# fp32 score tiles, a float32r mixture and the mask added by VectorE in a gated cross-attention kernel

## The chip, the cores and the metric

The kernel runs on one core of a Trainium2 chip. The metric is device microseconds for one execution; three runs of the kernel before gave a median of 1770.36 us (1759.2 to 1777.83). The core has five engines, each with its own in-order queue of instructions: TensorE (PE in the profile; its weight loads are shown apart as PEld), VectorE (DVE), ScalarE (ACT), GpSimd (POOL) and SyncE (SP), which here only starts DMA transfers. Engines wait for each other by semaphores.

## The reference

There are 16 sequences of 256 channels by 2048 positions. Per sequence (all sums in fp32):

```python
def xattn(x, cond):                       # x is layer-normed, 8 heads of 32 channels
    q, k, v = Wq @ x + bq, Wk @ cond + bk, Wv @ cond + bv      # 256x256 weights
    k, v = pad(k, 8, 7), pad(v, 8, 7)     # along positions
    # position t attends to the 16 keys t-8 .. t+7
    dots = einsum('bhdt,bhdtw->bhtw', qh, k_win) * hd ** -0.5
    out = einsum('bhtw,bhdtw->bhdt', softmax(dots), v_win)
    return Wo @ out + bo

def ffn(x):                               # flat: one token per channel row, H = 2048
    scores = softmax(flat @ router_weight.T + router_bias)     # 64 experts
    w_dense, w_sum = the 8 largest scores, in place, and their sum
    return flat * w_sum + w_dense @ expert_bias                # 64 x 2048

x = x + tanh(g_xattn) * xattn(layernorm(x), ctx)
x = x + tanh(g_ffn) * ffn(layernorm(x))
```

## The kernel before

Channels lie on the 128 partitions in two groups (g = 0, 1), positions along the free axis. A sequence b is cut into 4 chunks of 512 positions. One call `step(b, c)` of each engine's program is called a **pass** here: c = 0 to 3, so there are 64 passes; the steady part is a loop over pairs of sequences, and the first and last sequences are written out ahead of it and behind it. All engines walk the same passes, and each has its own hand-written order of work inside one. Offsets make it a pipeline: in pass c the scores and softmax belong to chunk c, attend, output projection and residual to chunk c - 1, queries to c + 1, values and keys (from the context) to c + 1 and c + 2, row transposes to c - 1 and c - 2. Names with `live(b, c, off)` say which.

**Projections** (L1137) are products of a 256x256 weight with 512 columns in three float32r pairs: high x high, high x low, low x high, where a value's low part is the value less its rounded high part. ScalarE writes the high parts (`context_high` c_hi L616, `x_high` x_hi L632, `attention_high` att_hi L602) and GpSimd the low ones (`context_low` c_lo L477, `x_low` x_lo L483, `attention_low` att_lo L472). `centre` (L624) puts LN1, the layer norm of x, on the queries' input.

**Scores.** A chunk has 4 units (u = 0 to 3) of 4 heads by 8 blocks of 32 queries against 48 keys. TensorE first lays the additive mask, 384 bf16 columns, into a bank of PSUM by a matmul with the identity (L1191), then adds 96 fp16 matmuls of 32x32x48 (L1197): keys and queries are held as pairs of fp16, high and low, and three of the four products are summed. `queries_low` (L867) and `keys_low` (L874) on VectorE make the low halves. There are two score banks, ps_s; unit u + 2 waits until the bank of unit u has been read.

**Softmax.** VectorE takes the negated maximum out of the bank (`largest` L896), then adds it while it moves the scores to SBUF (`shift` L902), which frees the bank (`sh_rdy`). ScalarE takes the exponential (`exponent` L636), VectorE sums (`total` L907) and inverts (`invert` L911), GpSimd multiplies (`normalise` L496), ScalarE writes the fp16 high half (`high` L642), GpSimd the low half (`low` L503), VectorE transposes (`turn` L917), and TensorE multiplies with the values (`attend` L1161).

**Banks ps_j.** The projections of values, keys and output share two banks, one for each g. ScalarE's `output_bias(g)` (L661) empties a bank for `values(g)`, and the reads of keys and values empty it for the next.

**Second half.** x1, the residual sum, is transposed (`rows`, L1178), the router's eight fp32 matmuls of 64 columns (L1237) run in every pass, and once a sequence, in pass c = 1, VectorE works out the eight weights (`router_logits`, `router_weights`), and in the passes c = 2 and 3 `mixture` (L1215) multiplies the 64 experts, a ones row below them, in fp32: four matmuls of 512 columns a pass. `finish` (L930) adds the result. The layer norms' 1/sqrt is a chain of small VectorE operations (`inverse_root`, L785 to L793), once for x (nt_in, rs_in) and once for x1.

## Time and profile before

| | |
|---|---|
| median of 3 runs | 1770.36 us (1759.2 to 1777.83) |
| profiled execution, its own time | 1767.75 us |
| its span, mean granted clock of TensorE | 1765.8 us, 0.966 |
| TensorE matmul (PE), busy | 1584.4 us (90%) |
| TensorE weight load (PEld) | 1248.9 us (71%) |
| VectorE (DVE) | 1446.9 us (82%) |
| ScalarE (ACT) | 1202.0 us (68%) |
| GpSimd (POOL) | 1134.9 us (64%) |
| DMA, mean share of 16 engines; HBM traffic | 42%; 96 GB/s |

Busy times of matmuls overlap a little with their neighbours in a timeline, because matmuls are pipelined; the distance from one start to the next is what one holds the engine. One fp32 matmul of 512 columns appears as two records, a float32r one as one. Shares over the whole span are means over passes that differ, so the rows below take the steady part, twelve sequences of it, and single passes.

### The profile page before, as it was taken

Reading aid. Unit: us, or ns where it says so; the run is one execution under the profiler, and the core shown is the slowest. Engines: PE = TensorE matmul, PEld = TensorE weight load, DVE = VectorE, ACT = ScalarE, POOL = GpSimd, SP = SyncE. Lnnn points to the kernel's source line nnn. Section 1 sums busy time; section 2 is a strip of 40 time slices with the busy share of each in tenths; the row PEclk is TensorE's granted clock in tenths of the full one; section 3 lists DMA queues with packets and bytes.
Section 4 is the critical chain, followed back from the end, with each engine's and each line's share of the span. In section 5 each row is a group of like instructions: output and inputs, shape, how many; then the busy total and the mean of one; then the engine's idle time right before and its main releaser. Section 6 shows DMA issues by size and latency. Waiting matters only on the chain.

```text
span 1765.8 us, 85313 instructions
## 1 busy us (share of the span) xinstructions
PE 1584.4 (90%) x36324; PEld 1248.9 (71%) x36324; DVE 1446.9 (82%) x3185; ACT 1202.0 (68%) x1996; POOL 1134.9 (64%) x1108
## 2 busy tenths in 40 slices
PE   2899999999899998999989999899989999999986
PEld 1677777777677777677767777777777777777763
DVE  4588888888789887889877887797888888898763
ACT  3677777677677767667666775676767777776752
POOL 2477766676666766666666765666756676775751
PEclk9899999999999999899999998898999999999996
DMA  6344444444534444444544534345444345433331
GB/s 203 100 122 123 105 134 118 120 129 134 148 94 142 122 107 132 120 122 115 143 109 126 147 93 135 91 127 146 101 135 122 95 142 145 121 83 118 64 76 72
DMA packets 365592, 211.26 MB, mean 120 GB/s; under 512 B 294480, under 2 KB 295504, under 8 KB 361040
## 3 DMA queue, kind: packets, MB, share of 16 engines
q1 hardware_dynamic: 365200, 205.61, 42.1%
q8 instruction: 298, 4.88, 1.2%
q14 instruction: 94, 0.77, 0.1%
HBM read 136.35 MB, written 33.55 MB: 96 GB/s over the span
## 4 chain that ended last, share of the span: by engine, by line
PE 64%; DVE 22%; issue 10%; ACT 2%; POOL 1%; SPq 0%; DMA 0%; DVEq 0%; POOLq 0%; ACTq 0%
PE ps_j L1137 24%; PE ps_s L1197 12%; PE ps_a L1161 7%; PE ps_s L1137 6%; PE ps_a L1215 6%; PE ps_r L1237 5%; DVE prob_t L917 2%; PE ps_s L1191 2%; DVE nt_in L789 2%; PE ps_t L1178 2%; DVE kv_win L874 2%; DVE p_sum L907 1%; DVE st_in L797 1%; DVE neg_max L896 1%; DVE score L902 1%
## 5 line engine op out<-in xcount | busy, mean ns | idle before, releaser
L1197 PE MATMUL ps_s<-kv_win,q_pair 32*32 32x48 f16 x24576 | 259.6, 185 | 65.4 <-issue 64.2
L1197 PEld LDWEIGHTS ps_s<-kv_win,q_pair 32*32 32x32 f16 x24576 | 221.1, 89 | 135.1 <-issue 133.5
L503 POOL TENSOR_TENSOR prob<-score,prob 128x384 f16<-128x384 f32 x256 | 262.4, 1034 | 64.9 <-ACT prob L642 64.8
L896 DVE TENSOR_REDUCE neg_max<-ps_s 128x8 f32<-128x384 f32 x256 | 140.4, 549 | 181.5 <-PE ps_s L1197 181.0
L496 POOL TENSOR_TENSOR score<-score,p_inv 128x384 f32<-128x384 f32 x256 | 212.8, 831 | 74.8 <-DVE p_inv L911 74.3
L1161 PEld LDWEIGHTS ps_a<-prob_t,v_diag 128*128 128x128 f16 x6528 | 201.6, 97 | 54.6 <-issue 33.1
L1161 PE MATMUL ps_a<-prob_t,v_diag 128*128 128x64 f16 (+1 forms) x6528 | 211.3, 190 | 30.3 <-DVE prob_t L917 14.6
L491 POOL TENSOR_TENSOR x<-x,x_res 128x512 f32<-128x512 f32 x128 | 163.5, 1277 | 84.1 <-ACT x L661 83.3
L472 POOL TENSOR_TENSOR att_lo<-att,att_hi 128x512 fp32r<-128x512 f32 x128 | 163.0, 1278 | 82.5 <-ACT att_hi L602 82.5
L661 ACT ACTIVATE x<-ps_j,bo_col 128x512 f32<-128x512 f32 x128 | 87.5, 683 | 184.6 <-PE ps_j L1137 184.6
L917 DVE STREAM_TRANSPOSE prob_t<-prob 128x512 f32<-128x512 f32 x256 | 179.7, 702 | 30.6 <-issue 17.6
L483 POOL TENSOR_TENSOR x_lo<-x_in,x_hi 128x1024 fp32r<-128x1024 f32 x64 | 160.0, 2499 | 64.2 <-ACT x_hi L632 64.2
L1137 PE MATMUL ps_j<-c_hi,wkv_hi 128*128 128x512 f32 x512 | 175.1, 424 | 24.3 <-POOL c_lo L477 22.4
L642 ACT ACTIVATE prob<-score 128x384 f16<-128x384 f32 x256 | 157.0, 632 | 21.2 <-DVE prob_t L917 18.7
L477 POOL TENSOR_TENSOR c_lo<-c_in,c_hi 128x1024 fp32r<-128x1024 f32 x64 | 151.2, 2362 | 21.1 <-ACT c_hi L616 21.1
L580 ACT ACTIVATE kv_win<-ps_j,kv_bias 128x512 f16<-128x512 f32 x128 | 108.2, 846 | 80.8 <-PE ps_j L1137 80.8
L636 ACT ACTIVATE score<-score,e_scale 128x384 f32<-128x384 f32 x256 | 154.0, 601 | 13.6 <-DVE score L902 13.4
L1137 PE MATMUL ps_j<-c_hi,wkv_lo 128*128 128x512 f32 x512 | 162.6, 399 | 0.0
L1137 PE MATMUL ps_j<-c_lo,wkv_hi 128*128 128x512 f32 x512 | 161.4, 397 | 0.0
L1215 PE MATMUL ps_a<-ex,wd_t 65*128 65x512 f32 x256 | 147.1, 684 | 1.9 <-issue 0.7
L572 ACT ACTIVATE kv_win<-ps_j,kv_bias 128x512 f16<-128x512 f32 x128 | 107.4, 839 | 59.8 <-PE ps_j L1137 54.1
L459 POOL TENSOR_TENSOR pool_pad<-ident 128x1 f32<-128x1 f32 x64 | 12.4, 193 | 208.2 <-DVE kv_win L874 208.2
(153 smaller groups left out, 3758.2 us busy)
## 6 DMA issues: line engine op xcount, KB each, us to landing
v_diag<-v_turn SPq DMA_DIRECT2D x512, 68.0 KB
c_in<-ctx_dram SPq DMA_DIRECT2D x64, 512.0 KB, 4.4
x_in<-x_dram SPq DMA_DIRECT2D x64, 512.0 KB, 6.2
x_res<-x_dram SPq DMA_DIRECT2D x64, 512.0 KB, 5.0
out_dram<-x SPq DMA_DIRECT2D x32, 1024.0 KB, 4.7
c_sq<-ctx_dram SPq DMA_DIRECT2D x60, 512.0 KB, 5.3
x<-ctx_dram SPq DMA_DIRECT2D x4, 512.0 KB, 7.0
wr<-wrT_dram SPq DMA_DIRECT2D x1, 512.0 KB, 11.0
```

The costliest lines, as they stand in the source:

```text
L472: pool.tensor_tensor(att_lo[:, g], att[:, g], att_hi[:, g], ALU.subtract).then_inc(al_rdy[g], 1)
L483: pool.tensor_tensor(x_lo[:], x_in[:, :, cols(ch)], x_hi[:], ALU.subtract).then_inc(xl_rdy, 1)
L491: pool.tensor_tensor(rows, rows, x_res[:, g], ALU.add).then_inc(x1_rdy[g], 1)
L496: pool.tensor_tensor(score[:, u], score[:, u], p_inv[:, u, :].unsqueeze(2).to_broadcast([P, HALF, KEYS]), ALU.mult).then_inc(pm_rdy, 1)
L503: pool.tensor_tensor(part(prob[:, u % 2], 1)[:, :, 0:KEYS], score[:, u], part(prob[:, u % 2], 0)[:, :, 0:KEYS], ALU.subtract).then_inc(pl_ ...
L642: act.activation(part(prob[:, u % 2], 0)[:, :, 0:KEYS], score[:, u], ACT.Copy).then_inc(ph_rdy, 1)
L896: dve.tensor_reduce(neg_max[:, u], scores_of(u), AX, ALU.max, negate=True).then_inc(mx_rdy, 1)
L917: dve.transpose(prob_t[:, u // 2, (u % 2) * CHUNK:(u % 2 + 1) * CHUNK], prob[:, u % 2].rearrange("p n k -> p (n k)")).then_inc(pt_rdy, 1)
L1137: ins = pe.matmul(dst[:], w[:, i, o], v[:, i], start=(n == 0), stop=(n == 2 * G + 1))
L1161: ins = pe.matmul(ps_a[g][:, q0:q1], part(v_diag[:, g, j], kv), part(prob_t[:, g, lo:hi], kp), start=(j == 0 and n == 0), stop=(j == NB), ...
L1197: ins = pe.matmul(s[head(h), n * KEYS:(n + 1) * KEYS], part(q_pair[head(h), g, at:at + SUB], kq), part(kv_win[c % 2][head(h), 0, g, at:at ...
L1215: pe.matmul(ps_a[j % 2][:], wd_t[:, g], ex[:, cols(j)], start=True, stop=True).then_inc(mix_mm, 1)
```

## The change

Six things change.

1. **Scores in fp32.** Keys and queries are stored dense, as fp32, by ScalarE alone. `queries_low` and `keys_low` go. A unit is 32 fp32 matmuls. Keys and queries are no longer scaled (only the values are, which stay fp16 pairs), so the scale of the exponent is a constant.
2. **The mask.** TensorE puts only two columns of it beside the scores, with the start flag; `masked` on VectorE adds the mask while it moves the scores to SBUF, which now frees the bank (`mk_rdy`). `largest` and `shift` then read the SBUF tile.
3. **The mixture** in float32r: the weights' rows [high; low] against [experts high; experts high], and [weights; ones' weight] against the experts' low part and ones. The router's work grows by two stages, and two more transposes make the weights' columns.
4. **Start.** The keys' weights need no scale; the work for the first queries (`first_statistics`, `first_queries`) moves behind the first pass; GpSimd splits the experts.
5. **Halo.** GpSimd's copy of the edge columns between two key windows moves from the head of a pass to its end.
6. **The order** of every engine is written anew.

```diff
-            dve.tensor_reduce(neg_max[:, u], scores_of(u), AX, ALU.max, negate=True).then_inc(mx_rdy, 1)
+        def masked(u):
+            need(dve, s_mm, done(UNITS, b, c, 0, u))
+            need(dve, pl_rdy, done(UNITS, b, c, 0, u - SCORE_SLOTS))
+            dve.tensor_tensor(score[:, u], scores_of(u), mask[:], ALU.add).then_inc(mk_rdy, 1)
+            dve.tensor_reduce(neg_max[:, u], score[:, u], AX, ALU.max, negate=True).then_inc(mx_rdy, 1)
...
-            dve.tensor_tensor(score[:, u], scores_of(u), neg_max[:, u, :].unsqueeze(2).to_broadcast([P, HALF, KEYS]),
+            dve.tensor_tensor(score[:, u], score[:, u], neg_max[:, u, :].unsqueeze(2).to_broadcast([P, HALF, KEYS]),
                               ALU.add).then_inc(sh_rdy, 1)
...
-                need(pe, sh_rdy, done(UNITS, b, c, 0, u - 2))
+                need(pe, mk_rdy, done(UNITS, b, c, 0, u - 2))
-            pe.matmul(s[:, 0:HALF * KEYS], ident_b[:], mask[:].rearrange("p n k -> p (n k)"),
+            pe.matmul(s[:, HALF * KEYS:HALF * KEYS + 2], ident_b[:], mask[:, 0, 0:2],
                       start=True, stop=False, skip_group_check=True)
             for n in range(HALF):
-                for kq, kk in ((0, 0), (0, 1), (1, 0)):
-                    for h in range(HPG):
-                        ins = pe.matmul(s[head(h), n * KEYS:(n + 1) * KEYS],
-                                        part(q_pair[head(h), g, at:at + SUB], kq),
-                                        part(kv_win[c % 2][head(h), 0, g, at:at + KEYS], kk),
+                for h in range(HPG):
+                    ins = pe.matmul(s[head(h), n * KEYS:(n + 1) * KEYS], q_col[head(h), g, at:at + SUB],
+                                    kv_win[c % 2][head(h), 0, g, at:at + KEYS],
...
-            act.activation(part(q_pair[:, g], 0), ps_s[g][:], ACT.Identity,
+            act.activation(q_col[:, g], ps_s[g][:], ACT.Identity,
-            act.activation(part(kv_win[(c + off) % 2][:, 0, g, OWN], 0), ps_j[g][:], ACT.Identity,
-                           bias=kv_bias[parity(c, off, par)][:, 0, g:g + 1]).then_inc(kh_rdy[g], 1)
+            act.activation(kv_win[(c + off) % 2][:, 0, g, OWN], ps_j[g][:], ACT.Identity,
+                           bias=bias_kv[:, 0, g:g + 1]).then_inc(kh_rdy[g], 1)
...
-            pe.matmul(ps_a[j % 2][:], wd_t[:, g], ex[:, cols(j)], start=True, stop=True).then_inc(mix_mm, 1)
+            pe.matmul(ps_a[j % 2][:], wd_both[:, g], ex_hi[:, cols(j)], start=True, stop=False)
+            pe.matmul(ps_a[j % 2][:], wd_one[:, g], ex_lo[:, cols(j)], start=False, stop=True).then_inc(mix_mm, 1)
...
-        dve.scalar_tensor_tensor(wkv_lo[:], wkv_raw[:], kv_scale[q][:], wkv_hi[:],
+        dve.scalar_tensor_tensor(wkv_lo[:, 1], wkv_raw[:, 1], v_scale[q][:], wkv_hi[:, 1],
...
+        def experts_split():
+            pool.tensor_copy(ex_hi[:], staged).then_inc(ex_rdy, 1)
+            pool.tensor_tensor(ex_lo[0:E], staged[0:E], ex_hi[0:E], ALU.subtract).then_inc(ex_rdy, 1)
```

The router's new operations, at the end of `router_weights`:

```diff
+            dve.tensor_copy(wd_cat[:, :, 0:E], wd[:, :, 0:E]).then_inc(small, 1)
+        if stage == 6:
+            dve.tensor_tensor(wd_cat[:, :, E:2 * E], wd[:, :, 0:E], wd_cat[:, :, 0:E], ALU.subtract).then_inc(wd_rdy, 1)
+            dve.tensor_copy(wd_cat[:, :, 2 * E:3 * E + 1], wd[:]).then_inc(small, 1)
+        if stage == 7:
+            dve.tensor_tensor(wd_cat[:, :, 3 * E + 1:3 * E + 2], wd[:, :, E:E + 1], wd_cat[:, :, 3 * E:3 * E + 1],
+                              ALU.subtract).then_inc(wd_rdy, 1)
```

TensorE's order in a pass was: attend(0), rows(1), attend(1), scores(0), router (c = 1), scores(1), mixture(0), mixture(1), output(0), scores(2), mixture(2), output(1), mixture(3), scores(3), values(1), rows(0), values(0), queries(1), keys(1), queries(0), keys(0). It is now: attend(0), queries(1) of the same chunk, rows(1), scores(0), attend(1), router, scores(1), scores(2), mixture(0), mixture(1), output(0), output(1), scores(3), mixture(2), values(0), values(1), mixture(3), queries(0) of the next chunk, rows(0), keys(0), keys(1). On VectorE `turn(2)` and `turn(3)` of a chunk both open the next pass, and the chain of the root of x1 stands at the end of pass c = 0, ahead of them; `ln1` (pass c = 3) stands between shift(0) and total(0), and `finish(0)` (c = 2, 3) behind shift(1).

**VectorE, softmax in pass c = 0 of the loop.** The lines are largest L896, shift L902, total L907 and invert L911; rows L293 (L292 after) are register work. Before:

```order
L902 TENSOR_TENSOR score<-ps_s,neg_max 128x384
L293 REGISTER_ALU
L896 TENSOR_REDUCE neg_max<-ps_s 128x8
L293 REGISTER_ALU
L902 TENSOR_TENSOR score<-ps_s,neg_max 128x384
L907 TENSOR_REDUCE p_sum<-score 128x8
L293 REGISTER_ALU
L896 TENSOR_REDUCE neg_max<-ps_s 128x8
L911 RECIPROCAL p_inv<-p_sum 128x8
L293 REGISTER_ALU
L902 TENSOR_TENSOR score<-ps_s,neg_max 128x384
L907 TENSOR_REDUCE p_sum<-score 128x8
```

In the kernel after, masked is L887, largest L892, shift L897, total L902 and invert L906. The same place, from shift(0):

```order
L897 TENSOR_TENSOR score<-score,neg_max 128x384
L902 TENSOR_REDUCE p_sum<-score 128x8
L292 REGISTER_ALU x2
L887 TENSOR_TENSOR score<-ps_s,mask 128x384
L892 TENSOR_REDUCE neg_max<-score 128x8
L906 RECIPROCAL p_inv<-p_sum 128x8
L897 TENSOR_TENSOR score<-score,neg_max 128x384
L292 REGISTER_ALU
L887 TENSOR_TENSOR score<-ps_s,mask 128x384
L892 TENSOR_REDUCE neg_max<-score 128x8
L897 TENSOR_TENSOR score<-score,neg_max 128x384
L902 TENSOR_REDUCE p_sum<-score 128x8
```

Before, shift(1) to shift(3) each stood behind a total or a largest alone and read the bank; now each masked stands in the queue ahead of largest and shift of its unit, and masked(2) behind shift(1).

**GpSimd, the head of pass c = 0.** Before, from the halo (L459 to L465):

```order
L459 TENSOR_TENSOR pool_pad<-ident 128x1
L461 COPY kv_win<-kv_win 128x4x24
L465 COPY kv_win<-kv_win 128x4x8
L472 TENSOR_TENSOR att_lo<-att,att_hi 128x512 x2
L293 REGISTER_ALU
L477 TENSOR_TENSOR c_lo<-c_in,c_hi 128x1024
L483 TENSOR_TENSOR x_lo<-x_in,x_hi 128x1024
L293 REGISTER_ALU
L491 TENSOR_TENSOR x_1<-x_1,x_res 128x512
L293 ISA
L496 TENSOR_TENSOR score<-score,p_inv 128x384
L491 TENSOR_TENSOR x_1<-x_1,x_res 128x512
```

After (c_lo L479, att_lo L474, normalise L498, x_lo L485, low L505, residual L493):

```order
L479 TENSOR_TENSOR c_lo<-c_in,c_hi 128x1024
L474 TENSOR_TENSOR att_lo<-att,att_hi 128x512 x2
L292 ISA
L498 TENSOR_TENSOR score<-score,p_inv 128x384
L292 REGISTER_ALU
L485 TENSOR_TENSOR x_lo<-x_in,x_hi 128x1024
L505 TENSOR_TENSOR prob<-score,prob 128x8x48
L292 REGISTER_ALU
L498 TENSOR_TENSOR score<-score,p_inv 128x384
L292 REGISTER_ALU
L493 TENSOR_TENSOR x_1<-x_1,x_res 128x512 x2
```

x_lo stood ahead of normalise(0) (L496 before) and of both residuals; it now stands between normalise(0) and low(0).

**ScalarE, from centre in pass c = 0.** Before (exponent L636, context_square L650, output_bias L661, high L642, values_high L580):

```order
L632 ACTIVATE x_hi<-x_in 128x1024
L293 REGISTER_ALU
L636 ACTIVATE score<-score,e_scale 128x384
L293 ISA
L650 ACTIVATE c_sq,sq<-c_sq 128x1024
L661 ACTIVATE x_1<-ps_j,bo_col 128x512
L293 REGISTER_ALU
L636 ACTIVATE score<-score,e_scale 128x384
L661 ACTIVATE x_1<-ps_j,bo_col 128x512
L293 REGISTER_ALU
L636 ACTIVATE score<-score,e_scale 128x384
L293 REGISTER_ALU
```

After (exponent L651, centre L639, x_high L647, output_bias L676, high L657), from exponent(0):

```order
L651 ACTIVATE score<-score 128x384
L292 ISA
L639 ACTIVATE x_in<-x_in,neg_mean_in 128x512 x2
L292 ISA
L647 ACTIVATE x_hi<-x_in 128x1024
L292 REGISTER_ALU
L651 ACTIVATE score<-score 128x384
L292 REGISTER_ALU
L651 ACTIVATE score<-score 128x384
L676 ACTIVATE x_1<-ps_j,bo_col 128x512
L292 REGISTER_ALU
L657 ACTIVATE prob<-score 128x8x48
```

exponent(0) moved ahead of centre and x_high, and output_bias(0), which stood behind exponent(0), now stands behind exponent(2).

## Rows read from the trace of the kernel before

**Rows 1.** Stretches: start:end, length; busy us (instructions) of PE, PEld, DVE, ACT, POOL; clock; DMA.

```profile
278.81:1549.75 1270.94, 1175.46 (x27217) 928.89 (x27217) 1086.53 (x2377) 895.63 (x1488) 843.58 (x816) 0.97 0.45 123
805.04:830.61 25.57, 22.43 (x565) 18.29 (x565) 23.78 (x63) 19.32 (x36) 17.61 (x17) 1.00 0.42 106
830.61:857.56 26.95, 25.63 (x573) 19.78 (x572) 22.75 (x41) 19.10 (x30) 17.50 (x17) 1.00 0.44 116
857.56:886.40 28.84, 25.55 (x571) 19.57 (x571) 25.93 (x54) 19.44 (x31) 17.30 (x17) 1.00 0.48 141
886.40:912.08 25.68, 22.34 (x563) 18.19 (x563) 18.57 (x43) 17.34 (x28) 17.47 (x17) 1.00 0.47 124
```

**Rows 2.** TensorE's waits, 278.81 to 1549.75: us in total, times, longest.

```profile
PE ps_s L1197 <- issue: 50.8, 61, 3.2
PE ps_s L1191 <- DVE score L902: 19.3, 12, 1.6
```

**Rows 3.** Timeline of TensorE, pass c = 2: start, duration, instruction.

```profile
952.23 0.63 PE L1137 MATMUL ps_j<-att_lo,wo_hi 128*128 128x512 f32 x2
952.70 0.34 PE L1191 MATMUL ps_s<-mask,ident_b 128*128 128x384 bf16 x1
952.96 0.93 PE L1197 MATMUL ps_s<-kv_win,q_pair 32*32 32x48 f16 x96
953.83 1.13 PE L1215 MATMUL ps_a<-ex,wd_t 65*128 65x512 f32 x2
...
956.21 1.03 PE L1215 MATMUL ps_a<-ex,wd_t 65*128 65x512 f32 x2
957.07 0.33 PE L1191 MATMUL ps_s<-mask,ident_b 128*128 128x384 bf16 x1
```

**Rows 4.** The same timeline a little earlier: the router's matmuls.

```profile
946.53 2.00 PE L1237 MATMUL ps_r<-wr,x_t 128*128 128x64 f32 x16
948.36 0.33 PE L1191 MATMUL ps_s<-mask,ident_b 128*128 128x384 bf16 x1
```

**Rows 5.** VectorE's groups: busy us, mean ns of one; idle before.

```profile
L902 DVE TENSOR_TENSOR score<-ps_s,neg_max 128x384 f32<-128x384 f32 x256 | 139.6, 545 | 4.1
L907 DVE TENSOR_REDUCE p_sum<-score 128x8 f32<-128x384 f32 x256 | 138.2, 540 | 2.7 <-ACT score L636 2.4
...
L874 DVE SCALAR_TENSOR_TENSOR kv_win<-ps_j,kv_bias,kv_win 128x512 f16<-128x512 f32 x128 | 100.4, 784 | 14.3 <-ACT kv_win L572 13.8
...
L867 DVE SCALAR_TENSOR_TENSOR q_pair<-ps_s,bq_col,q_pair 128x512 f16<-128x512 f32 x128 | 96.3, 810 | 0.0
...
L911 DVE RECIPROCAL p_inv<-p_sum 128x8 f32<-128x8 f32 x256 | 46.5, 182 | 0.1
```

**Rows 6.** Timeline of VectorE, ends of LN1's root chain.

```profile
648.90 2.27 DVE L789 TENSOR_TENSOR nt_in<-rs_in 128x2 f32<-128x2 f32 x1
...
651.59 0.16 DVE L789 TENSOR_TENSOR nt_in<-rs_in 128x2 f32<-128x2 f32 x1
```

**Rows 7.** Timeline of GpSimd in the same stretch.

```profile
648.81 2.34 POOL L477 TENSOR_TENSOR c_lo<-c_in,c_hi 128x1024 fp32r<-128x1024 f32 x1
```

**Rows 8.** GpSimd's groups: busy us, mean ns of one; idle before.

```profile
L496 POOL TENSOR_TENSOR score<-score,p_inv 128x384 f32<-128x384 f32 x256 | 212.8, 831 | 74.8 <-DVE p_inv L911 74.3
...
L483 POOL TENSOR_TENSOR x_lo<-x_in,x_hi 128x1024 fp32r<-128x1024 f32 x64 | 160.0, 2499 | 64.2 <-ACT x_hi L632 64.2
```

**Rows 9.** ScalarE's groups: busy us, mean ns of one; idle before.

```profile
L636 ACT ACTIVATE score<-score,e_scale 128x384 f32<-128x384 f32 x256 | 154.0, 601 | 13.6 <-DVE score L902 13.4
...
L661 ACT ACTIVATE x<-ps_j,bo_col 128x512 f32<-128x512 f32 x128 | 87.5, 683 | 184.6 <-PE ps_j L1137 184.6
L624 ACT ACTIVATE x_in<-x_in,neg_mean_in 128x512 f32<-128x512 f32 x128 | 84.7, 709 | 66.5 <-DVE rs_in L793 66.5
...
L632 ACT ACTIVATE x_hi<-x_in 128x1024 fp32r<-128x1024 f32 x64 | 67.7, 1057 | 2.0
```

**Rows 10.** Timeline of TensorE: the first projection.

```profile
34.44 1.19 PE L1137 MATMUL ps_j<-c_hi,wkv_hi 128*128 128x512 f32 x2 [17.99 <-POOL c_lo L477]
```

502 lines of the change are left out of this document (241 added, 261 removed).

## The prediction

> **What bounds the kernel now.** I read the trace from the coarse to the fine. First the stretch in the steady loop that holds twelve sequences, 278.81 to 1549.75 us [rows 1]: 1270.94 / 12 = 105.9 us per sequence, in which TensorE is busy 1175.46 / 12 = 98.0 us, VectorE 90.5, ScalarE 74.6 and GpSimd 70.3. TensorE has 92% of the time, so it is the bound, but VectorE is close behind. The four passes of one sequence, in the same group, take 25.57, 26.95, 28.84 and 25.68 us (c = 1, 2, 3, 0). TensorE has nearly the same work in each (22 or 25 us, the larger where the mixture is). VectorE has not: 18.57 us in the plain pass c = 0, and 23.78, 22.75 and 25.93 in the others, 16.8 us more in all. What TensorE waits for [rows 2] is small: 50.8 us of the stretch is "issue", time in the score matmuls for which no engine is the cause, and 19.3 us are waits for VectorE to free a score bank.
>
> **The change part by part.** *TensorE.* From one start to the next [rows 3], a mask matmul holds it 952.96 - 952.70 = 0.26 us, the 96 fp16 score matmuls of a unit 953.83 - 952.96 = 0.87, a pair of float32r projections 0.47, one fp32 mixture (two records) 957.07 - 956.21 = 0.86. The mask of 384 columns becomes one of 2. A matmul that narrow is not among the small ones there, so I bound it: not below nothing, not above 0.26; the columns are most of it, and I take 0.11. That is 0.15 x 256 = 38 us. The mixture becomes two float32r matmuls, 0.47 instead of 0.86: 0.39 x 128 = 50 us. The scores become 32 fp32 matmuls, which the trace shows as two records each, 64 instead of 96. Bounds: at today's spacing 64 x 0.87 / 96 = 0.58 us a unit; by the router, the nearest fp32 row with small tiles, 16 records take 948.36 - 946.53 = 1.83 us [rows 4], 0.114 each one after the other, four heads side by side 64 x 0.114 / 4 = 1.83. Between them I take the column rate of the fp32 mixture: 0.43 us a record of 512 columns is 0.040 for 48, so two records x 8 blocks = 0.65, and 0.1 to start: 0.75, 0.12 x 256 = 31 us less. It lies near the low end because a record's weights here are a 32x32 tile and not 128x128. Two more transposes per sequence cost about 0.25 x 16 = 4 us. TensorE's book falls by 38 + 50 + 31 - 4 = 115 us, and if half of "issue" goes with a third fewer score records, by 30 more.
>
> The Trainium skill ("FP8 and Floating Point Precision", TensorE Precision Notes) has true fp32 as 4 passes through the array. The mixture row agrees (0.86 against 0.47 / 2 for one float32r pass, 3.7 times); by that rule alone scores would go from 3 to 4 passes and cost 0.87 x 4 / 3 = 1.16 us, an estimate, so 74 us more and not 31 less. That would fill waiting time first and give about 1775.
>
> *VectorE.* Gone per sequence are the query and key corrections, 8 x 0.810 + 8 x 0.784 = 12.8 us; new are 16 mask additions, for which the row that also reads a score bank and one SBUF tile stands at 0.545 [rows 5]: 8.7 us. Half the weight correction goes (about 1 us), the router's split adds four operations (about 1.5 us, 0 to 4). Net 3.6 us less, if the shift still cost 0.545. But it will not. The shift now has both inputs in SBUF (score and neg_max); before, one was in PSUM. What such operations do in this kernel is seen on two-element ones [rows 6]: nt = rs x rs takes 0.16 us at 651.59 but 2.27 at 648.90. GpSimd's c_lo was running, 648.81 for 2.34 [rows 7]: both end at 651.15 to 651.17. So a VectorE operation with two SBUF inputs stands until GpSimd's current one ends. The plain shift and the reductions do not show this (0.545 and 0.540 on the mean, 16 a sequence).
>
> The Trainium skill ("SBUF — State Buffer", Who interferes with whom) says the same: with two SBUF inputs VectorE and a reading GpSimd instruction exclude each other, and the later one blocks. The trace agrees.
>
> What one shift waits is bounded by 0 and a whole x_lo, 2.50 us [rows 8]. Where each falls follows from the new order. Take pass c = 0 and count from the end of exponent(0). VectorE does total(0) 0.54, masked(1) 0.55, largest(1) 0.55, reciprocal 0.18: at 1.82 GpSimd's normalise(0) is released, but shift(1) follows at once and has the port, so normalise(0) runs from 2.37 to 3.20. ScalarE has meanwhile done centre (2 x 0.71) and x_high (1.06), so GpSimd goes straight into x_low, 3.20 to 5.70. VectorE does masked(2) and largest(2) and reaches shift(2) at 3.47: it stands 2.2 us. It ends at 6.25. Queued behind it are total(1), total(2) and masked(3). Waiting for it is exponent(2), 0.60, and behind that, in ScalarE's new order, output_bias(0), 0.68 [rows 9], which frees the bank that values(0) on TensorE needs: 7.6. Before, output_bias(0) stood behind exponent(0) alone. From there TensorE runs values(0), values(1), queries(0), rows and both keys, five projections of 3 x 0.47 and 0.5 = 7.5: 15.1. Then the next pass starts, and ScalarE needs keys_high, high(3), the copies, square, c_hi, query, attention and exponent(0), 13 instructions at the mean of pass c = 0 (17.34 / 28 = 0.62 [rows 1]), 8.1. The loop closes at 23.2, with the releases 23.4 us.
>
> TensorE's own work in that pass is 22.3 - 4 x 0.27 = 21.2 (mask and scores), so it now waits 2.2 us a pass, and its gains end in that wait. The issue time lies there too and is worth nothing more. The other passes carry 16.8 us more VectorE work. Part falls into waits for exponent(0) and for banks; LN1, the LN root ahead of the last two turns, and finish(0) lie in the chain. I take two thirds on the path: 11.1. So a sequence is 4 x 23.4 + 11.1 = 104.7, against 105.9: 1.2 less, over 15 sequences 18 us.
>
> *Start.* The first projection waits 17.99 us until 34.44 for c_lo [rows 10]; the c_hi from which it is made stands on ScalarE behind LN1 of the queries. Now c_hi stands behind V's scaled weights and could come some 14 us earlier. LN1 then stands behind it, and the first score matmul has queries and x_low in front: I take 13 us less. Not more than 18; and 8 if GpSimd's split of the experts, two operations over 2048 columns in front of its pass 0 (three x_lo, 7.5 us), delays it.
>
> *Nothing.* Dense fp32 evictions of keys and queries shorten ScalarE, which has 30 us of idle a sequence. The halo's move and SP's queue, in order the same in the loop, hide behind TensorE's two projections before scores(0); uncovered they would cost about 1 us a pass. Earlier release of score banks is worth at most 19 us, and is in the loop above.
>
> Sum: 1765.8 - 18 - 13 = 1735 span. The execution was 1767.75, 2 more than its span, and the median 2.6 above it; against that stand some 4 us for cheaper mixtures in the tail. Forecast **1735 us**.
>
> **The rivals.** *TensorE stays the bound.* If x_low does not catch shift(2), say because x_high is late, the loop is 23.4 - 2.2 = 21.2, TensorE's own work. A sequence is 4 x 21.2 + 11.1 = 95.9, so 1765.8 - 150 - 13 = 1603, with the tail **1610**. For it speaks that TensorE had 92%; against it, that GpSimd is busy two thirds of the time, so a shift rarely finds it idle.
>
> *Slower: the LN chains lie on the path.* The root of x1 now stands ahead of the last two prob transposes, for which attend(1) waits, and LN1 stands inside the softmax, ahead of total(0). Both have many dependent operations with two SBUF inputs, and one already lost 2.1 us to c_lo. If none of the 16.8 us is hidden, a sequence is 4 x 23.4 + 16.8 = 110.4: 1765.8 + 68 - 13 = **1820**. It is slower than now by 1% from 108 us a sequence, so from 14.4 of the 16.8 us. Against it: before, TensorE waited little in those passes [rows 2].
>
> **How the numbers follow.** Shift waits take the gain, 0.50, own range 1690 to 1785; TensorE stays the bound, 0.25, 1590 to 1670; slower, 0.25, 1780 to 1860. The 8-in-10 range leaves out the outer parts of the last two: 1605 to 1830. About 1% is what a measurement of this kernel tells from no change; faster means under 1752, slower over 1788. Faster: all of the second and 0.32 of the first, 0.57. Same: 0.16 of the first and 0.04 of the third, 0.20. Slower: 0.23.
>
> **What would show it.** Right: the shift's mean near 1 us, shift(2) about 2.5 and ending with x_lo; TensorE idle some 2 us a pass before values(0), put down to output_bias; mask additions at 0.55; a score unit at 0.75; mixtures at 0.47; passes c = 0 near 23.4; the first projection near 20 us. Wrong: shifts at 0.55, or values(0) ready when TensorE comes; a unit above 1.2 us, which would make TensorE the bound from the other side; passes c = 1 and 3 over 29 us.

## The result and the profile after

The changed kernel takes 1848.99 us (median of 10 runs, 1832.39 to 1866.67) and the kernel before, run beside it, 1758.69 us. The ratio is 1.0469, with a 95% interval of 1.0413 to 1.0524: 4.7% slower. The forecast was 1735 us, and the range ended at 1830.

| | before | after |
|---|---|---|
| profiled execution, its own time | 1767.75 us | 1854.44 us |
| span, mean granted clock | 1765.8, 0.966 | 1852.6, 0.912 |
| PE busy | 1584.4 (90%) | 1551.0 (84%) |
| DVE busy | 1446.9 (82%) | 1534.3 (83%) |
| ACT busy | 1202.0 (68%) | 1146.3 (62%) |
| POOL busy | 1134.9 (64%) | 1188.4 (64%) |

The stretches of the trace after, with the columns of [rows 1]: the twelve sequences, one each of the passes c = 1, 2, 3 and 0, and one more pass c = 1.

```profile
290.43:1624.41 1333.98, 1155.53 (x21097) 973.88 (x21097) 1144.72 (x2413) 854.85 (x1501) 880.60 (x817) 0.92 0.44 117
850.27:885.26 34.99, 26.91 (x436) 22.95 (x437) 30.61 (x78) 18.06 (x36) 18.71 (x18) 0.81 0.36 98
885.26:911.57 26.31, 24.93 (x448) 20.82 (x447) 22.05 (x40) 17.88 (x31) 18.51 (x17) 0.93 0.41 97
911.57:944.67 33.10, 25.73 (x444) 21.11 (x443) 25.10 (x54) 19.15 (x33) 19.77 (x22) 0.90 0.49 151
944.67:967.85 23.18, 21.17 (x434) 17.88 (x435) 18.29 (x31) 16.10 (x27) 15.99 (x13) 1.00 0.38 88
1194.24:1220.61 26.37, 21.35 (x437) 18.03 (x437) 25.20 (x70) 18.25 (x37) 17.51 (x18) 1.00 0.43 106
```

The answer to the first of [rows 1] is 1333.98 / 12 = 111.2 us per sequence, where it was 105.9. TensorE is busy less (1155.53 us, 1175.46 before), although part of its work now runs at half rate: its column of the granted clock says 0.92 for the stretch, 0.81 for the pass c = 1 of 34.99 us, and 1.00 for another pass c = 1, which takes 26.37. Means over the twelve sequences, from one start of attend(0) to the next (us):

| pass | before | after | forecast |
|---|---|---|---|
| c = 0 | 24.7 | 24.05 | 23.4 |
| c = 1 | 25.4 | 31.6 | } 81.3 together |
| c = 2 | 27.1 | 25.3 | } |
| c = 3 | 28.7 | 30.2 | } |
| sequence | 105.9 | 111.2 | 104.7 |

So the loss is in c = 1 (6.2 us) and c = 3 (1.5). In c = 1 it is uneven: nine of the twelve passes have a long wait ahead of attend(1) and take 30.5 to 35.0 us, the other three 26.4 to 27.3. In c = 3 it lies in the five passes that end a round of the loop (33.4 us on the mean, 29.8 before); the other seven take 27.9, as before. The passes c = 0 that follow a round's end take 24.2, 26.6 before, the other seven 23.9, 23.3 before: what c = 3 loses and c = 0 gains on the mean lies at the round's end. What TensorE waits for in the twelve sequences, the answer to [rows 2] (us in total, times, longest):

```profile
PE ps_j L1133 <- ACT x L676: 65.2, 44, 3.5
PE ps_a L1157 <- DVE prob_t L912: 43.6, 21, 4.5
PE ps_a L1157 <- issue: 29.5, 11, 5.2
```

Of [rows 2] the wait for a score bank is gone from the stretch, and the "issue" of the score matmuls is 16.3 us, 50.8 before. The wait of values for output_bias is new. The wait of attend for the turns of the probabilities was there before, as the third line of the view of [rows 2]:

```profile
PE ps_a L1161 <- DVE prob_t L917: 12.9, 17, 2.3
```

It was some 0.6 us ahead of attend(1) in every pass c = 1, and is about 4.4 us in nine of the twelve now. The 29.5 us of "issue" (8.8 before) are no part of it: they stand in passes c = 3, 18.9 us of them at the five ends of a round.

VectorE's groups that answer to [rows 5]: the shift (L897) and the mask addition (L887).

```profile
L897 DVE TENSOR_TENSOR score<-score,neg_max 128x384 f32<-128x384 f32 x256 | 278.8, 1089 | 3.9
...
L887 DVE TENSOR_TENSOR score<-ps_s,mask 128x384 f32<-128x384 f32 x256 | 139.1, 544 | 66.1 <-PE ps_s L1192 64.5 <-issue 1.2
```

The addition costs what the forecast took for it (0.545). The shift, 545 ns in [rows 5], takes 1089.

**Pass c = 1.** The timeline of all engines there (start, duration, instruction):

```profile
853.31 0.16 DVE L807 SCALAR_TENSOR_TENSOR rs_x<-nt_x,rs_x 128x2 f32<-128x2 f32 x1
...
853.73 2.35 POOL L479 TENSOR_TENSOR c_lo<-c_in,c_hi 128x1024 fp32r<-128x1024 f32 x1 [1.21 <-ACT c_hi L631]
...
853.90 2.20 DVE L807 SCALAR_TENSOR_TENSOR rs_x<-nt_x,rs_x 128x2 f32<-128x2 f32 x1
...
856.04 1.26 POOL L474 TENSOR_TENSOR att_lo<-att,att_hi 128x512 fp32r<-128x512 f32 x1
856.13 1.18 DVE L803 TENSOR_TENSOR nt_x<-rs_x 128x2 f32<-128x2 f32 x1
...
857.63 1.30 DVE L912 STREAM_TRANSPOSE prob_t<-prob 128x512 f32<-128x512 f32 x2
...
858.99 2.75 PE L1157 MATMUL ps_a<-prob_t,v_diag 128*128 128x32 f16 x51 [4.37 <-DVE prob_t L912]
...
862.00 3.65 PE L1234 MATMUL ps_r<-wr,x_t 128*128 128x64 f32 x16
...
865.59 1.50 PE L1192 MATMUL ps_s<-kv_win,q_col 32*32 32x48 f32 x64
```

VectorE is in the chain of the root of x1, which stands ahead of the turns. One step of it (two-element operands, 0.16 us at 853.31, ahead of c_lo) takes 2.20 us beside GpSimd's c_lo, and a second 1.18 beside att_lo. So the turns come at 857.63, and attend(1) starts after a wait of 4.37 us. What follows runs at half rate: the granted clock is 0.50 from 858.99 to 868.31, the router's records take 3.65 us, 2.00 in [rows 4], and those of a score unit 1.50, 0.88 elsewhere.

**Pass c = 3.** There x_lo and shift(2) meet, as the forecast had them meet in c = 0:

```profile
927.29 2.35 POOL L485 TENSOR_TENSOR x_lo<-x_in,x_hi 128x1024 fp32r<-128x1024 f32 x1 [0.55 <-ACT x_hi L647]
...
927.80 2.26 DVE L897 TENSOR_TENSOR score<-score,neg_max 128x384 f32<-128x384 f32 x1
...
930.10 0.52 ACT L651 ACTIVATE score<-score 128x384 f32<-128x384 f32 x1 [2.47 <-DVE score L897]
...
930.53 0.67 ACT L676 ACTIVATE x<-ps_j,bo_col 128x512 f32<-128x512 f32 x1
...
931.34 1.19 PE L1133 MATMUL ps_j<-c_hi,wkv_hi 128*128 128x512 f32 x2 [3.21 <-ACT x L676]
...
932.33 1.05 PE L1133 MATMUL ps_j<-c_hi,wkv_lo 128*128 128x512 f32 x2
```

shift(2) stands until x_lo ends at 929.64. Behind it come exponent(2), output_bias(0) and, 3.21 us late, values(0), whose first pair then takes 932.33 - 931.34 = 0.99 us instead of 0.47. This pass also ends a round, and has 2.86 us of "issue" ahead of the next attend(0).

### The profile page after: what moved, and what is told of

It reads as the page before. It is cut to its first block, busy times and chain, and to the rows that moved or that the text cites. A ratio compares the mean times of both kernels' runs of the same rounds, so it can differ in the third digit from the quotient of the medians.

```text
span 1852.6 us, 69180 instructions
## 1 busy us (share of the span) xinstructions
PE 1551.0 (84%) x28162; PEld 1302.8 (70%) x28162; DVE 1534.3 (83%) x3226; ACT 1146.3 (62%) x2009; POOL 1188.4 (64%) x1110
## 4 chain that ended last, share of the span: by engine, by line
PE 32%; DVE 30%; issue 18%; POOL 13%; ACT 5%; DMA 1%; DVEq 0%; ACTq 0%; POOLq 0%; SPq 0%
PE ps_j L1133 11%; PE ps_a L1157 6%; DVE score L887 4%; PE ps_s L1133 4%; PE ps_r L1234 4%; DVE score L897 3%; POOL score L498 3%; PE ps_s L1192 3%; DVE neg_max L892 3%; POOL x L493 2%; DVE prob_t L912 2%; POOL x_lo L485 2%; POOL att_lo L474 2%; POOL prob L505 2%; DVE p_sum L902 2%
## 5 line engine op out<-in xcount | busy, mean ns | idle before, releaser
L505 POOL TENSOR_TENSOR prob<-score,prob 128x384 f16<-128x384 f32 x256 | 266.6, 1042 | 142.3 <-ACT prob L657 141.9
L498 POOL TENSOR_TENSOR score<-score,p_inv 128x384 f32<-128x384 f32 x256 | 238.1, 930 | 178.8 <-DVE p_inv L906 178.7
L651 ACT ACTIVATE score<-score 128x384 f32<-128x384 f32 x256 | 132.2, 517 | 244.1 <-DVE score L897 243.4
L897 DVE TENSOR_TENSOR score<-score,neg_max 128x384 f32<-128x384 f32 x256 | 278.8, 1089 | 3.9
L1192 PE MATMUL ps_s<-kv_win,q_col 32*32 32x48 f32 x16384 | 250.3, 211 | 17.7 <-issue 17.4
L474 POOL TENSOR_TENSOR att_lo<-att,att_hi 128x512 fp32r<-128x512 f32 x128 | 168.4, 1324 | 142.6 <-ACT att_hi L617 142.5
L1192 PEld LDWEIGHTS ps_s<-kv_win,q_col 32*32 32x32 f32 x16384 | 211.8, 111 | 32.5 <-issue 20.3
L479 POOL TENSOR_TENSOR c_lo<-c_in,c_hi 128x1024 fp32r<-128x1024 f32 x64 | 151.8, 2372 | 114.1 <-ACT c_hi L631 114.0
L1133 PEld LDWEIGHTS ps_j<-c_hi,wkv_hi 128*128 128x128 f32 x512 | 95.0, 206 | 181.5 <-issue 108.9
L657 ACT ACTIVATE prob<-score 128x384 f16<-128x384 f32 x256 | 162.8, 636 | 52.9 <-POOL score L498 49.8
L887 DVE TENSOR_TENSOR score<-ps_s,mask 128x384 f32<-128x384 f32 x256 | 139.1, 544 | 66.1 <-PE ps_s L1192 64.5
L493 POOL TENSOR_TENSOR x<-x,x_res 128x512 f32<-128x512 f32 x128 | 176.7, 1402 | 2.7 <-ACT x L676 2.6
L902 DVE TENSOR_REDUCE p_sum<-score 128x8 f32<-128x384 f32 x256 | 138.5, 541 | 45.3 <-ACT score L651 44.8
L595 ACT ACTIVATE kv_win<-ps_j,v_bias 128x512 f16<-128x512 f32 x128 | 106.2, 842 | 97.6 <-PE ps_j L1133 97.6
L485 POOL TENSOR_TENSOR x_lo<-x_in,x_hi 128x1024 fp32r<-128x1024 f32 x64 | 157.1, 2455 | 6.8 <-ACT x_hi L647 6.8
L1234 PE MATMUL ps_r<-wr,x_t 128*128 128x64 f32 x1024 | 151.7, 310 | 4.2 <-issue 3.5
```

The source lines that it names most:

```text
L474: pool.tensor_tensor(att_lo[:, g], att[:, g], att_hi[:, g], ALU.subtract).then_inc(al_rdy[g], 1)
L485: pool.tensor_tensor(x_lo[:], x_in[:, :, cols(ch)], x_hi[:], ALU.subtract).then_inc(xl_rdy, 1)
L493: pool.tensor_tensor(rows, rows, x_res[:, g], ALU.add).then_inc(x1_rdy[g], 1)
L498: pool.tensor_tensor(score[:, u], score[:, u], p_inv[:, u, :].unsqueeze(2).to_broadcast([P, HALF, KEYS]), ALU.mult).then_inc(pm_rdy, 1)
L505: pool.tensor_tensor(part(prob[:, u % 2], 1)[:, :, 0:KEYS], score[:, u], part(prob[:, u % 2], 0)[:, :, 0:KEYS], ALU.subtract).then_inc(pl_ ...
L887: dve.tensor_tensor(score[:, u], scores_of(u), mask[:], ALU.add).then_inc(mk_rdy, 1)
```

## The experiments

Each ratio is against the kernel before on the same chip. The kernel before varied from chip to chip by about 1%, so ratios compare better than times.

**1. The chain of x1 behind the turns.** The edit, in VectorE's order:

```diff
                 if routing:
+                    need(dve, aggr2, b * (G + 1))
+                    inverse_root(root2, (b - 1) * ROOT, mv_x1, ..., ln2_rdy)
                     router_logits(b, 0)
...
                         dve.bn_aggr(mv_x1[:, g], st_x1[:, g]).then_inc(aggr2, 1)
-                    need(dve, aggr2, b * (G + 1))
-                    inverse_root(root2, (b - 1) * ROOT, mv_x1, ..., ln2_rdy)
```

(The lines taken out stood at the end of pass c = 0; here and below "..." marks what is left out.)

> Edit: of the changed kernel alone, the chain of the root of x1 (12 dependent VectorE operations) moves from the end of pass c = 0 to pass c = 1, behind shift(2) and just ahead of the router's logits that need it. In the trace of the changed kernel pass c = 1 takes 31.6 us (25.5 before), and TensorE waits there for prob_t or issue ahead of attend(1), 73.1 us in the twelve sequences, 6.1 us each. Theory 'chain ahead of the turns': the wait goes, c = 1 comes to 25 to 27 us, the whole falls by 5 us x 15 = 75 us, to about 1775. Rival 'VectorE's load': the chain costs the same wherever it stands, the wait turns up at another place of the same pass, c = 1 stays over 30 us and the time within 15 us of 1849. Rival 'shift collisions': the same as this second, since the shifts are not touched.

Measured: 1821.95 us, ratio 1.0249 (1.0167 to 1.033). The wait of attend(1) for the turns is gone (43.6 us in twelve sequences, now 2.2). The expectation counted the 29.5 us of "issue" in with it; they are in other passes, stay at 26.9 and have another cause, of which experiment 7 shows the larger part. c = 1 takes 29.0 us instead of 31.6, no more. Half of the theory stands: the chain held the turns. The rest of the gain that it expected went into a new wait. The logits stand behind the chain, and ScalarE's exponential of the logits, which values_high is queued behind, now waits for them (12.2 us in the changed kernel):

```profile
ACT lg L734 <- DVE lg L1074: 45.4, 12, 3.9
```

**2. The mask back on TensorE.** The edit undoes part 2 alone:

```diff
-                    pe.matmul(s[:, HALF * KEYS:HALF * KEYS + 2], ident_b[:], mask[:, 0, 0:2], ...)
+                    pe.matmul(s[:, 0:HALF * KEYS], ident_b[:], mask[:].rearrange("p n k -> p (n k)"), ...)
...
-                    dve.tensor_tensor(score[:, u], scores_of(u), mask[:], ALU.add).then_inc(mk_rdy, 1)
-                    dve.tensor_reduce(neg_max[:, u], score[:, u], ...)
-                    dve.tensor_tensor(score[:, u], score[:, u], neg_max..., ALU.add).then_inc(sh_rdy, 1)
+                    dve.tensor_reduce(neg_max[:, u], scores_of(u), ...)
+                    dve.tensor_tensor(score[:, u], scores_of(u), neg_max..., ALU.add).then_inc(sh_rdy, 1)
```

(TensorE waits for `sh_rdy` again where it waited for `mk_rdy`.)

> Edit: of the changed kernel alone, part 2 is undone: TensorE lays all 384 columns of the mask again, masked goes, largest and shift read PSUM, the shift frees the bank. Order, fp32 scores and mixture stay. Theory 'shift collisions': the shift falls from 1.089 us to 0.545 on the mean (139 us of VectorE time), the waits for output_bias (65.2 us in twelve sequences) fall under 20, passes c = 1 and 3 get 2 to 3 us shorter each; TensorE pays 0.15 x 16 = 2.4 us more per sequence for the mask. Together about 4 to 5 us per sequence less: 1780. Rival 'chain ahead of the turns': the wait ahead of attend(1) stays (no less than 50 us in twelve sequences), c = 1 stays over 30 us, and the time falls by less than 20 us or rises with TensorE's 2.4 us per sequence.

Measured: 1617.18 us, ratio 0.9115 (0.9052 to 0.9178). This is more than three times the gain that the theory expected, and it alone turns a loss of 4.7% into a gain of 8.85%: the rest of the change, taken together, is a gain. Its stretches: the twelve sequences, the passes c = 1, 2, 3 (the last pass of a round of the loop) and 0, and a pass c = 3 inside a round.

```profile
262.84:1411.41 1148.57, 1099.71 (x21098) 907.13 (x21097) 945.82 (x2220) 856.23 (x1501) 850.29 (x817) 0.99 0.51 135
356.38:378.83 22.45, 22.04 (x438) 18.02 (x438) 21.09 (x66) 18.39 (x37) 16.87 (x18) 1.00 0.49 125
378.83:402.41 23.58, 23.58 (x447) 19.62 (x446) 20.20 (x42) 17.87 (x31) 18.67 (x18) 1.00 0.45 106
402.41:432.15 29.74, 23.79 (x444) 19.20 (x443) 22.68 (x50) 19.25 (x33) 19.27 (x22) 0.95 0.58 175
432.15:455.28 23.13, 23.13 (x434) 19.32 (x435) 14.98 (x28) 16.10 (x26) 16.02 (x13) 0.91 0.44 109
501.31:525.64 24.33, 23.45 (x443) 19.37 (x443) 21.80 (x49) 17.78 (x31) 16.84 (x18) 1.00 0.51 145
```

Sequences take 95.7 us. Passes c = 1 and 2 are now TensorE's own work (22.04 of 22.45 us, 23.58 of 23.58) at a clock of 1.00, in the same order in which they took 31.6 and 25.3. The chain of x1 stands where it stood, ahead of the turns, and costs next to nothing there, 2.3 us of waits for the turns in the twelve sequences: VectorE has 78.8 us per sequence instead of 95.4 and reaches the chain early enough. The shift, reading PSUM again:

```profile
L895 DVE TENSOR_TENSOR score<-ps_s,neg_max 128x384 f32<-128x384 f32 x256 | 140.2, 548 | 4.0
```

**3. The wait ahead of attend(1) filled.**

```diff
+                    if g == 1 and c == 1 and seq(b - 1):
+                        need(pe, ae_rdy[g], nth(b, c, -2))
+                        for _ in range(16):
+                            pe.matmul(ps_a[g][:], wo_hi[:, 0, 0:P], wo_hi..., start=True, stop=True)
                     need(pe, pt_rdy, done(UNITS, b, c, -1, 2 * g + 1))
```

> Edit: 16 float32r matmuls of 512 columns, whose results nothing reads, are put on TensorE ahead of attend(1)'s wait in pass c = 1 (into the bank that attend(1) then overwrites); at 0.23 us each they take 3.7 us of a wait of 4.4. Nothing else changes. Theory 'clock': in passes c = 1 of 33 to 35 us the granted clock is 0.81 and the matmuls behind the wait run at half their rate, where passes of 26.4 us have 1.00; with the wait filled the clock stays near 1.00 in c = 1, that pass comes to 28 or 29 us although the wait for the turns is as long, and the time falls by about 3 x 15 = 45 us, to 1805. Rival 'the wait alone': the clock is a by-product that costs nothing on the path, c = 1 stays at 31 to 32, or grows by up to 1 us where the wait was shorter than the filling; the time stays within 15 us of 1849.

Measured: 1839.42 us, ratio 1.0373 (1.0303 to 1.0444), 1% less than the changed kernel, with intervals that overlap; the sequences of the trace say the same (110.1 us, 111.2 without the filling). c = 1 falls to 29.3 us. Its clock is 1.00 in six of the twelve passes, as here, and 0.94 in the others; in the changed kernel it was 0.76 to 0.89 in the nine passes with the long wait.

```profile
294.30:322.88 28.58, 24.99 (x454) 20.92 (x453) 24.46 (x70) 18.21 (x37) 17.59 (x18) 1.00 0.37 97
```

By the traces the mechanism holds and its size does not: of the 3 us expected 2.4 came in c = 1, and more than half of that was given back in the other passes, since ScalarE and VectorE are as late as before and TensorE waits for output_bias instead (65.2 us before the filling):

```profile
PE ps_j L1133 <- ACT x L676: 109.4, 48, 3.6
...
PE ps_a L1162 <- DVE prob_t L912: 8.0, 8, 4.7
```

So the fall of the clock takes part in the loss of c = 1, but with the late engines left as they are, about 1% at most was to be had from it in this pass, and the times alone do not tell that from nothing. The clock falls in other passes too, and there this run fills nothing.

**4. output_bias(0) ahead of exponent(2).**

```diff
                     exponent(1)
-                    exponent(2)
                 if before:
                     output_bias(0)
                 if now:
+                    exponent(2)
```

> Edit: on ScalarE output_bias(0) goes ahead of exponent(2) instead of behind it. In the changed kernel TensorE waits 65.2 us in twelve sequences for output_bias ahead of values(0). Theory 'shift(2) holds values(0)', the mechanism of the forecast: output_bias(0) no longer stands behind the exponent that waits for the shift which stands beside x_lo; that wait falls under 20 us, 4 us per sequence, and with it the clock's fall behind it in c = 3; the time falls by 40 to 60 us, to about 1800. Rival: the wait only moves on to values(1), the keys or the next pass, since the softmax is as late as before; the time stays within 15 us of 1849.

Measured: 1858.41 us, ratio 1.0487 (1.0412 to 1.0563): nothing. TensorE's waits in twelve sequences:

```profile
PE ps_a L1157 <- DVE prob_t L912: 60.7, 24, 4.5
PE ps_j L1133 <- DVE kv_win L871: 50.7, 36, 2.7
PE ps_j L1133 <- ACT x L676: 29.5, 31, 1.9
```

The wait for output_bias halves (65.2 to 29.5), and the waits for the turns and for values_low grow by more (43.6 to 60.7, 20.2 to 50.7). The rival holds: the wait only moves, and ScalarE's order is not the cause. That it merely decides which of TensorE's waits shows a late VectorE is argued here, and borne out by experiment 2.

**5. Only the collision taken away.** The negated maximum lies in the score bank, so the shift has one SBUF input:

```diff
-                    dve.tensor_reduce(neg_max[:, u], score[:, u], AX, ALU.max, negate=True).then_inc(mx_rdy, 1)
+                    dve.tensor_reduce(neg_of(u), score[:, u], AX, ALU.max, negate=True).then_inc(mx_rdy, 1)
...
-                    dve.tensor_tensor(score[:, u], score[:, u], neg_max[:, u, :].unsqueeze(2)..., ALU.add)
+                    dve.tensor_tensor(score[:, u], score[:, u], neg_of(u).unsqueeze(2)..., ALU.add)
```

(`neg_of(u)` is 8 columns of ps_s[u % 2] beside the scores, and TensorE waits for `sh_rdy` again.)

> Edit: of the changed kernel alone, the negated maximum (128x8) lies in the score bank of its unit instead of in SBUF, so the shift reads one operand from SBUF and one from PSUM; the bank is now freed by the shift, as in the kernel with the mask on TensorE. masked stays on VectorE with its 0.544 us x 256. This takes away the shift's collisions without taking away masked. Theory 'collision': the shift falls from 1.09 to about 0.55 us and the time comes near that of the kernel with the mask on TensorE (1617 us, ratio 0.912), 1640 at most, although VectorE has 139 us more work than there; TensorE saves the mask columns, 2.4 us per sequence. Rival 'load': what costs is the added masked, 8.7 us per sequence on an engine that was at 85%; then less than half of the gain of 230 us comes back and the time stays over 1730.

Measured: 1695.83 us, ratio 0.9605 (0.9541 to 0.9668).

```profile
L889 DVE TENSOR_TENSOR score<-ps_s,mask 128x384 f32<-128x384 f32 x256 | 139.3, 544 | 59.5 <-PE ps_s L1194 58.8 <-issue 0.2
L899 DVE TENSOR_TENSOR score<-score,ps_s 128x384 f32<-128x384 f32 x256 | 139.3, 544 | 3.9
```

The same operation over the same columns takes 544 ns instead of 1089 when its 128x8 operand lies in PSUM: the collision of the shift is shown. The Trainium skill ("SBUF — State Buffer", Who interferes with whom) counts SBUF inputs in the same way, one is free of GpSimd and two are not, and the trace agrees. The loss splits: of the 13.5 points between the changed kernel (1.0469) and the mask on TensorE (0.9115), 8.6 go with the shift's collision and 4.9 are left for masked itself (with the bank held until the shift behind it), less TensorE's longer mask matmul there. Both theories had a share; neither had it alone.

**6. Part 2 alone, on the kernel before.** The mask on VectorE and nothing else (two columns on TensorE, and `mk_rdy` in the place of `sh_rdy`, as in the change):

```diff
-                    dve.tensor_reduce(neg_max[:, u], scores_of(u), AX, ALU.max, negate=True).then_inc(mx_rdy, 1)
...
+                    dve.tensor_tensor(score[:, u], scores_of(u), mask[:], ALU.add).then_inc(mk_rdy, 1)
...
+                    dve.tensor_reduce(neg_max[:, u], score[:, u], AX, ALU.max, negate=True).then_inc(mx_rdy, 1)
...
-                    dve.tensor_tensor(score[:, u], scores_of(u), neg_max[:, u, :].unsqueeze(2)..., ALU.add)
+                    dve.tensor_tensor(score[:, u], score[:, u], neg_max[:, u, :].unsqueeze(2)..., ALU.add)
```

> Edit: of the kernel before, part 2 alone: two mask columns on TensorE, masked on VectorE right ahead of each largest, largest and shift from SBUF, bank freed by masked. Scores stay fp16 in three terms, the mixture fp32, every order as before. Theory 'collision and load of part 2': VectorE gets 16 x 0.545 = 8.7 us of additions and about 8.7 us of standing shifts per sequence on top of 90.5 of 105.9, so it becomes the bound: 108 us and waits, 114 per sequence or more, ratio 1.06 to 1.12, shift near 1.1 us. Rival 'the new order': part 2 costs only in the new order, where x_lo stands between normalise(0) and low(0); in the old order the shift stays under 0.8 us and the ratio within 0.98 to 1.02.

Measured: 1867.53 us, ratio 1.0582 (1.0502 to 1.0662). The old order is no shelter: the shift takes 959 ns there. The theory's figures (a ratio of 1.06 at least, 1.1 us) are a little too high; the rival's (1.02 at most, under 0.8 us) are far off.

```profile
L905 DVE TENSOR_TENSOR score<-score,neg_max 128x384 f32<-128x384 f32 x256 | 245.5, 959 | 2.8
```

```profile
292.90:1634.68 1341.78, 1194.23 (x27217) 954.34 (x27217) 1236.98 (x2569) 910.50 (x1488) 877.76 (x817) 0.94 0.43 117
```

The second fence is the stretch of twelve sequences: 111.8 us each, of which VectorE is busy 103.1 (90.5 in [rows 1]). It is the busiest engine now, with TensorE's 99.5 behind it.

**7. A longer loop body.** On the kernel with the mask on TensorE, four sequences in a round, and the split of the experts later:

```diff
-            with eng.Fori(2, B - 3, 2) as b:
-                for c in range(NCH):
-                    step(b, c, 0)
-                for c in range(NCH):
-                    step(b + 1, c, 1)
+            with eng.Fori(2, B - 5, 4) as b:
+                for i in range(4):
+                    for c in range(NCH):
+                        step(b + i, c, i % 2)
...
-                if isinstance(b, int) and b == -1 and c == 3:
+                if isinstance(b, int) and b == 0 and c == 2:
                     experts_split()
```

> Edit: the kernel with the mask on TensorE, and in it two things at places that the trace keeps apart: the loop's body holds four sequences instead of two (three rounds instead of six), and GpSimd's split of the experts moves from ahead of the first scores to pass c = 2 of the first sequence. In the kernel with the mask on TensorE the pass ahead of the loop's end takes 29.7 to 30.8 us where the same pass elsewhere takes 24.3, with 30.3 us of 'issue' on TensorE in the loop. Theory 'the loop's end': these 6 us belong to the jump, three of six go, 18 us less; the first attend comes some 5 us sooner: together 1595. Rival 'more code': what costs is loading instructions, whether there is a jump or not; a longer body gains nothing, only the start's 5 us remain: 1612.

Measured: 1598.99 us, ratio 0.9056 (0.8996 to 0.9116). The interval overlaps that of experiment 2, so the traces have to tell. The twelve sequences take 94.31 us each instead of 95.71, 16.8 us in all; the long passes c = 3 (29.7 to 30.8 us, five of twelve) are two now (29.6 and 29.7); the first attend comes at 80.99 instead of 83.76. The theory of the loop's end holds in the traces, 16.8 / 3 = 5.6 us for each jump saved, with 2.8 us at the start where 5 were expected.

**8. The chain moved, with the collision gone.** Experiments 5 and 1 together.

> Edit: the kernel with the negated maximum in PSUM, and in it the root of x1 moved to pass c = 1 ahead of the router's logits, the same move as in e1_root_late. Without shift collisions pass c = 1 took either 23.7 us or 28 to 30, 26.0 on the mean. Theory 'chain ahead of the turns': the long passes are those in which the chain, lengthened by c_lo and att_lo on GpSimd, holds the turns; they go, c = 1 comes to 23.7 each time and the time falls by 2.3 x 15 = 35 us, to 1660 (ratio 0.94). Rival 'collisions alone': with the shifts cured the chain matters no more; c = 1 keeps its long passes, now from another wait, and the time stays within 10 us of 1696.

Measured: 1735.92 us, ratio 0.9867 (0.9805 to 0.993): 2.6 points worse than experiment 5. c = 1 takes 28.4 us on the mean (27.6 to 29.1), where it took 23.7 in seven of twelve sequences; its five long passes there were those of the first sequence behind a jump, with 4.5 us of waiting for the turns. Neither theory had this. The wait is that of experiment 1, larger (12 times, so once a sequence):

```profile
ACT lg L733 <- DVE lg L1076: 57.2, 12, 4.9
```

Ahead of the turns the chain holds up TensorE only where VectorE is late; ahead of the logits it holds up ScalarE always, and by way of values_high and values_low TensorE's keys (31.0 us in twelve sequences, 13.7 in experiment 5); 26.9 us of waits of TensorE's row transposes for GpSimd's residual come on top, which experiment 5 has not. The place that I had taken for the fault was the better of the two.

**9. The same with the loop and the split of experiment 7.**

> Edit: e8_negmax_root with the loop's body of four sequences and the later split of the experts of e7_mask_pe_loop4. TensorE's own work is 2.4 us per sequence less here than with the mask on TensorE, VectorE has 8.7 us more. Theory 'TensorE bounds both': 1599 - 2.4 x 15 = 1563 at best, if VectorE's 8.7 us are hidden. Rival 'VectorE's masked is on the path': e8's time less the 18 us that the same two edits gave there, 1640; then the mask belongs on TensorE.

Measured: 1718.76 us, ratio 0.9776 (0.9712 to 0.9841). Sequences take 102.0 us, 7.7 more than in experiment 7. The time is experiment 8's less 17 us, as the rival had it (its 1640 us took experiment 8 at what was expected of it). Since the chain's bad place is in this kernel too, it doesn't settle whether masked could be hidden in a better order, and experiment 5 with the longer loop was not run; as built, the mask belongs on TensorE.

**10. The start.** On experiment 7, one square of the context goes behind x_hi:

```diff
-                if live(b, c, 7) and not (isinstance(b, int) and b == -1 and c == 2):
+                if live(b, c, 7) and not (isinstance(b, int) and b == -1):
                     context_square()
...
                     centre()
                     x_high()
+                if isinstance(b, int) and b == -1 and c == 3:
+                    context_square()
```

> Edit: e7_mask_pe_loop4 with one operation of the start moved: ScalarE's square of the context's next chunk, which waits for its transfer (until 48.1 us there), goes from ahead of the second pass's c_hi to behind x_hi. Question: where the 13 us went that the forecast put down for the start. Theory 'the square holds c_hi': the square is what holds c_hi, and TensorE's wait of 24.6 us for the second c_lo shortens to about 20; the first attend comes 4 to 5 us sooner than 80.99 us, the time is 1594. Rival 'c_in's transfer': c_hi waits for its own input all the same; the first attend stays within 1 us, and so does the time.

Measured: 1596.51 us, ratio 0.9019 (0.8952 to 0.9085). TensorE's wait for the second c_lo (us in total, times, longest) in experiment 7 and here:

```profile
PE ps_j L1130 <- POOL c_lo L478: 30.0, 2, 24.6
```

```profile
PE ps_j L1132 <- POOL c_lo L478: 26.1, 2, 20.0
```

The first attend starts at 75.65 us instead of 80.99. The square held c_hi. In the time these 5 us are within the noise: the interval overlaps that of experiment 7. This version beats both kernels, by 9.8% and 13.9% (0.9019 / 1.0469 = 0.861).

## Why the prediction was wrong

**TensorE's terms** that the trace shows apart were right but one. In the trace after, a mask of two columns and a score unit:

```profile
65.39 0.18 PE L1187 MATMUL ps_s<-mask,ident_b 128*128 128x2 bf16 x1
65.50 0.88 PE L1192 MATMUL ps_s<-kv_win,q_col 32*32 32x48 f32 x64
66.33 0.18 PE L1187 MATMUL ps_s<-mask,ident_b 128*128 128x2 bf16 x1
```

65.50 - 65.39 = 0.11 for the mask, as taken. A unit takes 66.33 - 65.50 = 0.83, not 0.75: it lies nearer to the fp16 unit (0.87), and 20 of the 31 us were not there. The forecast's "0.1 to start" stood on no row. Nor is the estimate of 1.16 us by the count of passes borne out at this shape. A mixture of two matmuls:

```profile
895.75 0.40 PE L1211 MATMUL ps_a<-ex_hi,wd_both 128*128 128x512 f32 x1
895.99 0.40 PE L1212 MATMUL ps_a<-ex_lo,wd_one 66*128 66x512 f32 x1
896.23 0.63 PE L1133 MATMUL ps_j<-att_hi,wo_hi 128*128 128x512 f32 x2
```

896.23 - 895.75 = 0.48, against 0.47. In experiment 2, at a clock of 0.99, TensorE is busy 1099.71 / 12 = 91.6 us per sequence, where the forecast's book, with the mask left on TensorE, gives 98.0 - 115 / 16 + 2.4 = 93.2.

**VectorE's terms** were right. With the shift's measured wait, 1.089 - 0.545, they give 90.5 - 3.6 + 16 x 0.544 = 95.6 us per sequence; the trace has 1144.72 / 12 = 95.4. "The shift's mean near 1 us" was 1.089, and shift(2) stands until x_lo ends.

**The pass c = 0** was nearly right: those at a clock of 1.00 take 23.1 to 24.3 us against 23.4, the mean of 24.05 holds four at 0.85 to 0.93. The forecast's mechanism is there, in the pass from 944.67 to 967.85:

```profile
955.91 2.39 POOL L485 TENSOR_TENSOR x_lo<-x_in,x_hi 128x1024 fp32r<-128x1024 f32 x1
...
956.35 2.37 DVE L897 TENSOR_TENSOR score<-score,neg_max 128x384 f32<-128x384 f32 x1
...
959.99 0.70 PE L1133 MATMUL ps_j<-c_hi,wkv_hi 128*128 128x512 f32 x2 [1.24 <-ACT x L676]
```

TensorE's own work is 21.17 us there (21.2 taken), but its wait for output_bias is 1.24 and not 2.2. That the sum fits all the same is luck in part: 0.77 us of other small waits, which were not in it, fill the rest.

**The step that failed** is "I take two thirds on the path: 11.1". The passes c = 1 to 3 take 87.1 us, 14.9 more than three of c = 0, so 89% of the 16.8 us and not 66%. The excess over c = 0 is 7.6 us in c = 1, 1.2 in c = 2 and 6.2 in c = 3. Its ground, that TensorE waited little in those passes before [rows 2], was no ground: that slack was what part 2 used up, and ahead of attend(1) in c = 1 there was none, since TensorE already waited 0.6 us there for the turns. The forecast let the shift stand beside GpSimd; the chain of x1, which it had put ahead of those turns, stands too, and the nine passes c = 1 in which TensorE waits for it take 33.2 us on the mean, the other three 26.9. In the quick pass c = 1 of the first fence TensorE needs 21.35 of 26.37 us and VectorE 25.20: the pass is VectorE's now, and what holds up its queue has little left to hide behind. With the 0.65 us of each of the four passes that is 3.8 + 2.6 = 6.4 us per sequence (111.2 - 104.7 = 6.5 by the totals), some 97 us over 15 sequences.

**The start** was the second failure. The first projection came at 19.00 us, as forecast, but the second one waited 24.6 us for c_lo, whose c_hi stood behind two squares that waited for transfers, and the first score matmul came at 65.50 instead of 63.04. The first attend came at 86.69 (81.42 before): 5 us lost where 13 were to be gained. I had counted the operations ahead of c_hi in the first pass and not in the second. 1735 + 97 + 18 = 1850.

**What was not in the sum at all** is TensorE's clock behind a wait. A wait was priced at its length. In c = 1 a wait of 4.4 us was followed by 9.3 us at the lower of the two clock levels (0.50, 858.99 to 868.31): TensorE is busy 26.91 us in the pass at 0.81 and 21.35 in the one at 1.00. Experiment 3 puts what this costs in c = 1 at about 1%, with intervals that overlap. Over all passes TensorE is busy 1155.53 us in the twelve sequences, where experiment 2 less its longer mask has 1099.71 - 0.15 x 192 = 1071: an estimated 7 us per sequence of slower work. How much of that is time, no run shows.

**The rival that came true** is "slower: the LN chains lie on the path", with 0.25 and 1820 us. It had the place (the chain of x1 ahead of the turns, LN1 in c = 3) and 110.4 us per sequence against 111.2. What it had not is the cause: experiment 2 leaves both chains where they are and they cost next to nothing, and experiments 1 and 8 move one and gain 2% or lose 2.6 points. The chains are where a VectorE that is behind becomes a wait of TensorE. Why it is behind is part 2.

What stays open: how the 4.9 points of masked divide between its own 8.7 us per sequence and the chains that it makes late. No run here has masked without the chains near the path, and none separates the clock's whole share from that of the waits ahead of its falls.

## What to carry to other kernels

An operation that is moved from the bound engine to one that is 85% busy can be paid there almost in full, pass by pass. Here a sequence takes 101.0 us in experiment 5 and 95.7 in experiment 2, where TensorE has 2.4 us more to do: that makes 7.7 of the 8.7 us of additions. Compare the moved work with the slack of the fullest pass, not of the mean. Before moving it, look at where each operand will lie afterwards: the mask cost 0.545 us a unit, but the shift behind it lost its PSUM operand and cost as much again. When a wait is found at one instruction, reordering around it may only rename it; first ask which engine is late, and take work off that one.

## What the runs showed of the hardware

- The same pass c = 1 took 26.37 us at a granted clock of 1.00 and 34.99 at 0.81; some 4 us of the difference are the wait ahead of the fall. A fall was also seen behind a much shorter wait. TensorE's timeline in a pass c = 2 of the changed kernel:

```profile
902.07 0.91 PE L1133 MATMUL ps_j<-c_hi,wkv_hi 128*128 128x512 f32 x2 [1.38 <-ACT x L676]
902.78 1.05 PE L1133 MATMUL ps_j<-c_hi,wkv_lo 128*128 128x512 f32 x2
903.63 1.05 PE L1133 MATMUL ps_j<-c_lo,wkv_hi 128*128 128x512 f32 x2
```

Behind a wait of 1.38 us a pair takes 903.63 - 902.78 = 0.85 us, against 0.47. Not every such wait does it: in another pass c = 2, behind a wait of 1.45 us until 340.06, the second pair takes 341.08 - 340.61 = 0.47.

- 32 fp32 matmuls of 32x32 tiles by 48 columns take 0.83 us, less than 96 in fp16 (0.87), although each shows as two records.
- The jump at the end of a round of the loop costs about 6 us: in experiment 2 the last pass of a round takes 29.7 to 30.8 us, the same pass elsewhere 24.3, and the pass that leaves the loop 24.8. The Trainium skill ("Runtime: NRT & Kernel Launch", Instruction fetch mechanics) has a taken branch, to a target that is not loaded, break the sequential loading of instructions; what the traces show fits, though they do not show the loading itself: 30.3 us of "issue" ahead of attend in the twelve sequences of experiment 2 and 16.9 in experiment 7.
